# Soft-MoE block: logits of the un-normalised gated input in one orientation, with the inverse norms multiplied in at the slot maxima

**Trace summary.** One profiled execution on the slowest core, in us unless ns is written; L12 is line 12 of the kernel. 1 busy time (PEld: TensorE's weight loads), 2 busy tenths in 40 slices (PEclk: granted clock), 3 DMA queues, 4 the chain that ended last, 5 costly groups with the idle time before them and its releaser, 6 DMA issues.

```text
span 131.1 us, 1997 instructions
## 1 busy us (share of the span) xinstructions
PE 108.6 (83%) x688; PEld 85.1 (65%) x688; DVE 86.4 (66%) x225; ACT 70.3 (54%) x133; POOL 55.8 (43%) x40
## 2 busy tenths in 40 slices
PE   0992743599464989999996999999999999999991
PEld 0781621376343778775685876878767767899991
DVE  2488999998999978739925216999975764000331
ACT  3335553999874775143695011679955939801100
POOL 7120099999999999899920021040000000000000
PEclk9999686557999999999999999999999999999999
DMA  3839999400000000000000000000000000000022
GB/s 109 258 90 345 352 290 295 149 0 0 0 5 0 2 0 0 5 0 0 0 5 0 0 0 0 2 0 0 5 0 0 0 0 0 5 0 0 9 71 80
DMA packets 7980, 6.81 MB, mean 52 GB/s; under 512 B 786, under 2 KB 6692, under 8 KB 7972
## 3 DMA queue, kind: packets, MB, share of 16 engines
q1 hardware_dynamic: 7808, 6.63, 16.9%
q10 hardware_dynamic: 164, 0.07, 0.2%
HBM read 6.18 MB, written 0.52 MB: 51 GB/s over the span
## 4 chain that ended last, share of the span: by engine, by line
PE 64%; DVE 19%; ACT 9%; issue 3%; DMA 2%; ACTq 0%; DVEq 0%
PE ps L1404 5%; PE ps L1446 5%; PE ps L1433 5%; PE ps L1413 5%; PE ps L1234 3%; PE ps L1363 3%; PE ps L1385 3%; PE ps L1237 3%; PE ps L1364 3%; DVE xqf L800 2%; DMA x_sb<-in_x_dram 2%; DVE stat L896 2%; PE ps L1300 2%; PE ps L1097 2%; PE ps L1389 2%
## 5 line engine op out<-in xcount | busy, mean ns | idle before, releaser
L501 POOL TENSOR_SCALAR permT<-slotrow,slot_id 128x1024 fp32r<-128x1024 f32 x8 | 23.7, 2977 | 0.6 <-PE ps L1237 0.6
L1083 DVE SCALAR_TENSOR_TENSOR dispT<-ps,rowsum,xn 128x128 f32<-128x128 f32 x8 | 2.8, 351 | 15.8 <-PE ps L1446 15.8
L1066 DVE TENSOR_REDUCE rowsum<-ps 128x1 f32<-128x512 f32 x16 | 11.0, 688 | 3.2 <-PE ps L1392 2.2
L691 ACT ACTIVATE hsq<-ps,rowsum 128x512 f32<-128x512 f32 x16 | 11.1, 695 | 1.6 <-DVE rowsum L1066 1.4
L491 POOL TENSOR_SCALAR perm<-iota_s,route 128x1024 fp32r<-128x1024 f32 x4 | 11.6, 2906 | 0.0
L491 POOL TENSOR_SCALAR permT<-iota_s,route 128x1024 fp32r<-128x1024 f32 x4 | 11.3, 2845 | 0.0
L1404 PEld LDWEIGHTS ps<-ident,hsq 128*128 128x128 f32 x64 | 7.9, 141 | 3.8 <-issue 1.9
L507 POOL TENSOR_TENSOR stat<-stat,neghalf 128x2 f32<-128x2 f32 x4 | 2.8, 706 | 17.3 <-DVE stat L1021 17.3
L1198 PE MATMUL ps<-ident,hr 128*128 128x128 f32 x32 | 5.1, 283 | 5.8 <-ACT hr L588 5.8
L1404 PE MATMUL ps<-ident,hsq 128*128 128x128 f32 x64 | 9.6, 273 | 0.2 <-issue 0.2
L1198 PEld LDWEIGHTS ps<-ident,hr 128*128 128x128 f32 x32 | 3.4, 140 | 7.5 <-ACT hr L588 7.4
(11 more groups left out here) (217 smaller groups left out, 291.9 us busy)
## 6 DMA issues: line engine op xcount, KB each, us to landing
wkey<-in_L_cond_w_key_dram SPq DMA_DIRECT2D x1, 2048.0 KB, 8.2
x_sb<-in_x_dram SPq DMA_DIRECT2D x2, 256.0 KB, 3.1
w_sb<-in_L_ffn_w_dram SPq DMA_DIRECT2D x2, 256.0 KB, 4.4
v<-in_L_ffn_w_dram SPq DMA_DIRECT2D x2, 256.0 KB, 9.9
out_dram<-dispT SPq DMA_DIRECT2D x4, 128.0 KB, 1.8
se<-n_L_ffn_slot_embeds_dram SPq DMA_DIRECT2D x1, 256.0 KB, 3.2
w<-in_L_cond_weight_dram ACTq DMA_DIRECT2D x1, 64.0 KB, 2.5
wr<-in_L_cond_w_recept_dram SPq DMA_DIRECT2D x1, 64.0 KB, 2.9
```

The source lines that it names most:

```text
L501: pool.tensor_scalar(permT[:, j, :], slotrow[:, :], slot_id[:, j:j + 1], None, ALU.is_equal)\
L691: act.activation(prob[:, u % PR, :], bank(u % 4), ACT.Exp, bias=rowsum[:, 0, u:u + 1], accum_out=rowsum[:, 1, u:u + 1]).then_inc(exp_ready, 1)
L1066: dve.tensor_reduce(rowsum[:, 0, u:u + 1], bank(u % 4), X, ALU.max, negate=True)\
```

**Old kernel.**

| | us |
|---|---|
| median of 3 runs | 135.52 |
| lowest and highest | 133.77 and 136.7 |
| the profiled execution's own time | 133.41 |
| its span, first to last instruction | 131.1 |

**Task.**

```python
def _L1_ffn_ref(x, gamma_x, gamma_slot, slot_embeds, w1, w2):
    def rms_norm(t, gamma):
        n = jnp.maximum(jnp.linalg.norm(t, axis=-1, keepdims=True), EPS)
        return t / n * jnp.sqrt(t.shape[-1]) * gamma
    xn = rms_norm(x, gamma_x)                     # (2, 512, 128)
    se = rms_norm(slot_embeds, gamma_slot)        # (8, 64, 128)
    logits = jnp.einsum('bsd,etd->bset', xn, se)  # 512 tokens x 512 slots per batch
    dispatch = jax.nn.softmax(logits, axis=1)     # over the tokens
    slots = jnp.einsum('bsd,bset->betd', xn, dispatch)
    h = jax.nn.gelu(slots @ w1, approximate=False)
    processed = h @ w2
    combine = jax.nn.softmax(logits.reshape(b, s, e * t), axis=-1)   # over the slots
    return jnp.einsum('bnd,bsn->bsd', processed.reshape(b, e * t, d), combine)
x = x + _L0_ffn_ref(_L0_cond_ref(x, cond_1024, L0_cond_weight), ...)
x = x + _L1_ffn_ref(_L1_cond_ref(x, itok_BxS_2_50255, cond_1024, ...), ...)
```

**Patch.** The logits are computed from the turned gated output without its norms, and in the slot orientation alone. VectorE multiplies each tile with a row of inverse norms while it takes the slot maxima, and stores the product. ScalarE subtracts the slot maximum, TensorE turns the result once, and an exponential of the turned tile gives the dispatch weights. The token maxima are taken from the turned tile plus a row of slot maxima; GpSimd adds them to the stored tile and a second exponential gives the combine weights. Rows that lie on the partitions are made from columns by turns of a broadcast column. The sums of both softmaxes come from a column of ones beside the matmuls' right-hand sides (129 columns), and the division follows afterwards. The stages of the two batches are interleaved.

```diff
-        rowsum = sb("rowsum", [P, 3, NL])
-        PR = NQ * QUAD * FC * C // S
-        prob = hsq[:, :, :, :, :].rearrange("p q a c n -> p (q a c n)").rearrange("p (r n) -> p r n", r=PR)
+        rzrow = gate
+        slotmax = sb("slotmax", [P, B, JS])
+        tokmax = sb("tokmax", [P, B, TB])
+        scratch = hsq[:, :, :, :, :].rearrange("p q a c n -> p (q a c n)").rearrange("p (r n) -> p r n", n=NS)
+        fold, smrow = scratch[:, 0:2, :], scratch[:, 2:4, :]
+        mrow = iota_s[:, :].rearrange("p (b n) -> p b n", b=B)
...
+            pool.memset(proc[:, :, :, D:D + 1], 1.0).then_inc(procone_ready, 1)
...
+            pool.memset(zn[:, :, D:D + 1], 1.0).then_inc(znone_ready, 1)
...
+            def token_norms(b):
+                c = slice(TB * b, TB * b + TB)
+                pool.wait_ge(zsum_ready, b + 1)
+                pool.tensor_scalar(stat[:, 8, c], zsum[:, c], 1e-24, None, ALU.max).then_inc(zclip_ready, 1)
                 pool.wait_ge(zclip_ready, b + 1)
-                for t in range(TB * b, TB * b + TB, 2):
-                    pool.tensor_tensor(stat[:, 9, t:t + 2], stat[:, 8, t:t + 2], neghalf[:, 0:2], ALU.pow)\
-                        .then_inc(zrms_ready, 1)
+                pool.tensor_tensor(stat[:, 9, c], stat[:, 8, c], neghalf[:, 0:TB], ALU.pow).then_inc(zrms_ready, 1)
+            def add_token_max(b):
+                pool.wait_ge(shifted_ready, JS * (b + 1))
+                pool.wait_ge(mrow_ready, b + 1)
+                for j in range(JS):
+                    pool.tensor_tensor(combP[:, b, j, :], combP[:, b, j, :], mrow[:, b, :], ALU.add)\
+                        .then_inc(drop_ready, 1)
+            def take_z_lo(b):
+                pool.wait_ge(zTh_ready, b + 1)
+                pool.tensor_tensor(zTl[:, b, :], zraw[:, S * b:S * b + S], zTh[:, b, :], ALU.subtract)                    .then_inc(zTl_ready, 1)
+            token_norms(0)
+            take_z_lo(1)
+            token_norms(1)
+            add_token_max(0)
+            add_token_max(1)
...
-            act.activation(spare[:, 1:2], ones[:, 0:1], ACT.Exp).then_inc(table_in, 1)
             for hf in range(NH):
                 act.wait_ge(eo_ready, hf + 1)
                 act.activation(eoh[:, HALF * hf:HALF * hf + HALF], bank(2 + hf), ACT.Copy).then_inc(eoh_ready, 1)
+            act.activation(spare[:, 1:2], ones[:, 0:1], ACT.Exp).then_inc(table_in, 1)
...
+            def shift(b, j):
+                act.wait_ge(slotmax_ready, JS * b + j + 1)
+                act.activation(combP[:, b, j, :], combP[:, b, j, :], ACT.Identity, bias=slotmax[:, b, j:j + 1],
+                               scale=-1.0).then_inc(shifted_ready, 1)
+            def dispatch_weights(b, i):
+                act.wait_ge(flipped, TB * b + i + 1)
+                act.activation(dispP[:, b, i, :], flip_bank(i), ACT.Exp, scale=-1.0).then_inc(disp_ready, 1)
+            def combine_weights(b):
+                for j in range(JS):
+                    act.wait_ge(drop_ready, JS * b + j + 1)
+                    act.activation(combP[:, b, j, :], combP[:, b, j, :], ACT.Exp, bias=slotmax[:, b, j:j + 1],
+                                   scale=-1.0).then_inc(comb_ready, 1)
+            def take_slots_hi(b):
+                act.wait_ge(slotT_ready, b + 1)
+                act.activation(slotsTh[:, b, :], bank(SLOTT_BANK), ACT.Copy, scale=beta[:, 2:3])\
+                    .then_inc(slotsTh_ready, 1)
+            def gelus(b):
                 for k in range(KF):
                     n = KF * b + k
                     act.wait_ge(up_ready, n + 1)
-                    act.activation(hT[:, b, k, :], bank(n % 4), ACT.Gelu).then_inc(hT_ready, 1)
-            for b in range(B):
-                act.wait_ge(down_ready, b + 1)
-                act.activation(proc[:, b, :, :], bank((6, 0)[b]).rearrange("p (j d) -> p j d", j=JS), ACT.Copy)\
-                    .then_inc(proc_ready, 1)
+                    act.activation(hT[:, b, k, :], up_bank(n), ACT.Gelu).then_inc(hT_ready, 1)
+            take_z_hi(0)
+            z_squares(0)
+            take_rzrow(0)
+            take_z_hi(1)
+            z_squares(1)
+            for j in range(JS):
+                shift(0, j)
+            take_rzrow(1)
+            for i in range(TB):
+                dispatch_weights(0, i)
+            for j in range(JS):
+                shift(1, j)
+            for i in range(TB):
+                dispatch_weights(1, i)
+            take_slots_hi(0)
+            act.activation(spare[:, 1:2], ones[:, 0:1], ACT.Gelu).then_inc(table_in, 1)
+            gelus(0)
+            take_slots_hi(1)
+            combine_weights(0)
+            gelus(1)
+            combine_weights(1)
...
+            def slot_largest(b, j):
+                dve.wait_ge(logit_ready, JS * b + j + 1)
+                dve.wait_ge(rzrow_ready, b + 1)
+                dve.tensor_tensor_reduce(combP[:, b, j, :], logit_bank(b, j), rzrow[:, b, :], 1.0, -3.0e38,
+                                         ALU.mult, ALU.max, slotmax[:, b, j:j + 1]).then_inc(slotmax_ready, 1)
+            def take_smrow(b):
+                dve.wait_ge(smrow_turned, b + 1)
+                dve.tensor_copy(smrow[:, b, :], bank(SMROW_BANK[b])).then_inc(smrow_ready, 1)
+            def token_largest(b, i):
+                dve.wait_ge(disp_ready, TB * b + i + 1)
+                dve.wait_ge(smrow_ready, b + 1)
+                if TB * b + i >= 2:
+                    dve.wait_ge(tokmax_ready, TB * b + i - 1)
+                dve.tensor_tensor_reduce(fold[:, i % 2, :], smrow[:, b, :], flip_bank(i), 1.0, -3.0e38,
+                                         ALU.subtract, ALU.max, tokmax[:, b, i:i + 1]).then_inc(tokmax_ready, 1)
+            def take_mrow(b):
+                dve.wait_ge(mrow_turned, b + 1)
+                dve.tensor_copy(mrow[:, b, :], bank(MROW_BANK[b])).then_inc(mrow_ready, 1)
+            def normalise_slots(b):
+                dve.wait_ge(slots_ready, b + 1)
+                dve.reciprocal(slotrd[:, b, 0:3], bank(SLOT_BANKS[0])[:, 0:3 * (D + 1)]
+                               .rearrange("p (j d) -> p j d", j=3)[:, :, D])
+                dve.reciprocal(slotrd[:, b, 3:4], slot_bank(3)[:, D:D + 1]).then_inc(slotrd_ready, 1)
+                dve.wait_ge(slotrd_ready, b + 1)
+                for j in range(JS):
+                    last = dve.tensor_scalar(slotn[:, b, j, :], slot_bank(j)[:, 0:D], slotrd[:, b, j:j + 1], None,
+                                             ALU.mult)
+                last.then_inc(slotn_ready, 1)
+            def take_slots_lo(b):
+                dve.wait_ge(slotsTh_ready, b + 1)
+                dve.scalar_tensor_tensor(slotsTl[:, b, :], bank(SLOTT_BANK), beta[:, 2:3], slotsTh[:, b, :],
+                                         ALU.mult, ALU.subtract).then_inc(slotsTl_ready, 1)
+            def z_sums(b):
+                dve.wait_ge(zsq_ready, b + 1)
+                dve.tensor_reduce(zsum[:, TB * b:TB * b + TB], zsq[:, b, :].rearrange("p (t d) -> p t d", t=TB), X,
+                                  ALU.add).then_inc(zsum_ready, 1)
...
-            for u in range(NL + LAG):
-                if u == 3:
-                    clip_norm(1)
-                if u == 4:
-                    normalise(1)
-                if u == 7:
-                    take_zn_lo(1)
-                if 2 <= u < NL + 2:
-                    v = u - 2
-                    dve.wait_ge(exp_ready, v + 1)
-                    dve.reciprocal(rowsum[:, 2, v:v + 1], rowsum[:, 1, v:v + 1]).then_inc(den_ready, 1)
-                    if is_dispatch(v):
-                        dve.wait_ge(den_ready, v + 1)
-                        dve.tensor_scalar(prob[:, v % PR, :], prob[:, v % PR, :], rowsum[:, 2, v:v + 1], None,
-                                          ALU.mult).then_inc(prob_ready, 1)
-                if u < NL:
-                    dve.wait_ge(logit_ready, u + 1)
-                    dve.tensor_reduce(rowsum[:, 0, u:u + 1], bank(u % 4), X, ALU.max, negate=True)\
-                        .then_inc(max_ready, 1)
-                v = u - LAG
-                if v >= 0 and not is_dispatch(v) and v % 2 == 0:
-                    b, i = v // (JS + TB), v % (JS + TB) - JS
-                    dve.wait_ge(probT_ready, v + 1)
-                    dve.tensor_copy(combP[:, b, :, P * i:P * i + P],
-                                    bank(4).rearrange("p (j n) -> p j n", j=JS)).then_inc(combP_ready[0], 1)
-                if u == 15:
-                    take_slots(0)
-            take_slots(1)
+            slot_largest(0, 0)
+            slot_largest(0, 1)
+            z_sums(1)
+            slot_largest(0, 2)
+            slot_largest(0, 3)
+            normalise(1)
+            for j in range(JS):
+                slot_largest(1, j)
+            take_smrow(0)
+            for i in range(TB):
+                token_largest(0, i)
+            take_smrow(1)
+            take_mrow(0)
+            normalise_slots(0)
```

(244 more changed lines are left out.)

82 lines of the change are left out of this document (30 added, 52 removed).

**Outcome.** New time over old: 0.9385, so faster.

The changed kernel takes 127.23 us (median of 4 runs, 125.51 to 129.23) against 135.56 us for the kernel before (133.77 to 136.7) on the same chip: 8.3 us less, a ratio of 0.9385 with a 95% interval of 0.922 to 0.955. In a later set of runs the same pair gave 0.9362 (0.9279 to 0.9445). Some executions of any kernel here take one to three per cent longer than its others; the ratios leave them out, the medians keep them. The profiled execution took 125.51 us, with a span of 123.5 us.

The account below looks back on a forecast made before the run. TensorE was taken to bound the kernel from the gather's end to 108.6 us. 7.7 us less TensorE work, minus 2.5 us of gaps and 0.3 us at the end, gave 4.9 us off 135.5: 130.3 us, range 126.5 to 134.5.

Parts of the forecast that it names:

- the main mechanism: Between gather and 108.6 us: TensorE bounds the kernel, so less TensorE work shortens it, about 7.7 us net.
- The net of TensorE work: Logits to down projection: logit matmuls, turns and sums removed, rows, slot turns and narrow matmuls added; about 7.7 us less.
- the turns and sums of the norms: On TensorE: eight turns of normalised tokens and eight small squared-sum matmuls go, about 2.5 us at a turn's price.
- it would all leave the path: From gather's end to 108.6 us, TensorE busy 27.22 of 27.40 us: work removed leaves the path unless hand-overs open gaps.
- The gaps: TensorE waits from hand-overs over two batches, mostly before dispatch sums and before slots are turned: about 2.5 us given back.
- The Exp load: Before the gather: moving the Exp table load behind the gather's copies may give some tenths of a us more.
- Gelu and Exp tables in turn: Near the end: alternating Exp and Gelu may expose some 1.28 us table loads, though the down projection covers them.
- the reciprocal behind the last matmul: At the kernel's end: a reciprocal after the last matmul adds 0.3 us.
- The way to end slower: Both batches: fused multiply-and-maximum at twice 0.687 us adds 11 us to VectorE, which paces; 138.5 us, chance of slower 0.07.

**Why the prediction was right, and which terms were mis-sized.**

**The forecast and the outcome.** The forecast was 130.3 us with a range of 126.5 to 134.5 us; the kernel took 127.23 us, 3.1 us less than forecast and near the low end of the range. The direction and the main mechanism were right, and the gain was put too small.

**The cause.** The kernel is 8.3 us faster (127.23 against 135.56 us) mainly because the logits of each batch are computed and passed through the engines in one orientation instead of two. The stretch from the first logit matmul to the first up matmul fell from 27.48 to 21.13 us. TensorE's busy time there fell from 27.30 to 20.22 us, VectorE's from 22.23 to 16.78 us, and ScalarE's from 19.23 to 13.50 us. With each logit tile computed twice in the changed kernel, and no other engine touched, this stretch grew from 21.0 to 26.6 us, the price of the 24 added matmuls to a tenth, and the time from 125.45 to 131.53 us. The projections and the combination behind it gave 0.97 us back (19.80 to 20.77 us), mostly for turns of slots that moved there. A further 2.0 us came from the gather, where turns of normalised tokens and small summing matmuls no longer stand between its matmuls, and 1.1 us from the Exp table load.

**The net of TensorE work was right.** The prediction priced 24 logit matmuls, half the turns, and the turns and sums of the norms at 11.5 us, the new rows, slot turns and narrow slots matmuls at 3.8 us, and forecast 7.7 us less. From the first value matmul to the last combine matmul, first before and then after the change, the profile shows 60.90 and 52.55 us of TensorE, 8.35 us less (length of the stretch, then busy time of TensorE's matmuls and weight loads, VectorE, ScalarE and GpSimd):

```profile
66.25:128.44 62.19, 60.90 (x409) 49.86 (x408) 30.87 (x74) 31.80 (x66) 2.98 (x5) 1.00 0.02 7
```
```profile
67.00:120.72 53.72, 52.55 (x409) 47.63 (x408) 28.29 (x78) 33.39 (x52) 14.19 (x16) 1.00 0.03 7
```

The largest part of the 0.65 us between is the turns and sums of the norms: put at about 2.5 us, they took 3.0 us in the kernel before's chain (1.19 us for the turns of the normalised tokens, 1.84 us for the sums). At a turn's 0.11 us, sixteen of them would have been 1.8 us; each of the eight summing matmuls stands in the trace as two records.

**That it would all leave the path was right for the whole change, and wrong as a reason.** The prediction argued that, with TensorE busy for 27.22 of 27.40 us, what leaves it leaves the path. With 3.7 us of logit matmuls left out of the kernel before, and nothing else changed, the stage lost only 1.4 us (27.1 to 25.7 us) and the time 1.2 us. In one part of that stage, 83.0 to 91.4 us, VectorE had 8.06 of 8.40 us as well as TensorE's 8.22 us, and once matmuls were gone the chain of waits there ran over VectorE and ScalarE, 81.84 to 91.36 us in that run. The change took 5.4 us from VectorE and 5.7 us from ScalarE at the same time, and in the kernel so relieved the same kind of matmul is worth its full price: 24 of them put back cost 5.6 us. So these runs put the full gain down to the relief of the other two engines, which no run gave to the kernel before by itself. The prediction did not count it as a condition.

**The gaps were put at 2.5 us; they are 1.2 us.** The two largest lie where the prediction put them, 0.4 us before the first batch's slots matmuls and 0.5 us before its slots are turned; 0.3 us stand before its down projection. The prediction followed the hand-overs with each 512-wide pass at its recorded duration, near 0.69 us. Passes in a row start closer together than that. Start and duration of the fused maxima (multiply and maximum in one pass, L1099) in the changed kernel's timeline, and four exponentials in one row:

```profile
86.20 2.06 ACT L750 ACTIVATE wkey<-ps 128x512 f32<-128x512 f32 x4 [0.54 <-PE ps L1485]
...
86.42 0.69 DVE L1099 CUSTOM_DVE_ANT_0 wval<-ps,gate 128x512 f32<-128x512 f32 x1
...
87.03 0.69 DVE L1099 CUSTOM_DVE_ANT_0 wval<-ps,gate 128x512 f32<-128x512 f32 x1
...
87.64 0.69 DVE L1099 CUSTOM_DVE_ANT_0 wval<-ps,gate 128x512 f32<-128x512 f32 x1
```

The starts are 0.61 us apart, the records 0.69 us long; the exponentials have records of 0.60 us and take 2.06 us for four, 0.49 us between starts. What this made of the miss of 1.3 us is an estimate from these rows, and no run isolates it. On the way to the first wait lie the four exponentials, 2.06 us where four passes of 0.69 us make 2.76 us. On the way to the second lie two copies on VectorE, 0.08 us shorter each. That is 0.9 us; the rest is open. The fused maxima held up neither wait: VectorE was idle for 1.03 us before the first of those two copies. The Trainium skill has such an overlap in the page "Perfetto Trace Analysis", section "Optimizing Scalar/DVE Operations": the write-acknowledgement part of an instruction's profiled latency overlaps with the next instruction. The trace agrees that neighbouring records overlap, by 0.08 us on VectorE and 0.11 us on ScalarE; which part of the instruction overlaps it does not show.

**The Exp load was "some tenths"; it is 1.1 us.** The kernel before had it between the gate's sigmoids and the copies that the gather waits for. Put back there in the changed kernel, it made TensorE wait 1.10 us before the gather; moved away in the kernel before, it took the same 1.1 us from that stretch.

**Gelu and Exp tables in turn cost the path nothing**, as forecast. With the tail in the old order and one pair of these loads less, the stretch of the projections and the combination was longer, 22.2 against 20.8 us, because the second up projection waited 1.6 us for its operand. TensorE waited for none of the loads in the changed kernel.

**The end.** The forecast 0.3 us for the reciprocal behind the last matmul measured 0.2 us of the chain. The way to end slower, a fused maximum at twice the plain one's time, did not come: 0.686 us against 0.687 us.

The account closes. From the first value matmul to the last combine matmul TensorE has 8.35 us less work and 0.1 us less idle time (1.29 us before, 1.1 us of it behind the Exp load; 1.17 us after), and the end is 0.1 us longer: 8.35 us, which is what the two profiled executions differ by from the first value matmul on. Against the forecast, 0.65 us of the 3.1 us come from the TensorE work, 1.3 us from the gaps, some 0.8 us from the Exp load, and the rest from the end and from 0.2 us of idle time in the kernel before's logits that the change removed. The median's 8.3 us has an interval of about 6 to 10.6 us, so the tenths are to be read from the traces and not from it.

**What to carry to other kernels.**

Here a full TensorE told what an added matmul costs, and not what a removed one gives. Look part by part, not over the whole stage, for a second engine that is nearly as busy (VectorE had 96% of 8.4 us here, and 81% of the stage), and count on the gain only if the change relieves it too. Some was lost even where VectorE had only four fifths, to a hand-over from ScalarE. When hand-overs are followed, take the distance between starts of neighbouring records, not the record's length. A table load belongs where the engine has nothing waiting behind it, and the stretch between two named events of a trace settled a microsecond here that the medians could not.

**What was unexpected of the hardware.**

- A ScalarE table load takes 1.28 us, and the next instruction starts 0.01 us behind it: 68.26 to 69.54 us and 69.55 us in the kernel before. The Trainium skill, page "ScalarE: Activation LUTs", section "What ACT_TABLE_LOAD costs", adds a drain of about 1.38 us to every switch; no such time stands between the sigmoids, the load and the next activation here, and the measurement decides.
- GpSimd takes 1.28 us for a 128x512 fp32 add and 1.04 us for a power over four columns, against 0.69 us for a 512-wide pass of VectorE; TensorE waited for neither here.
- A column of ones beside the operand is free here: the 32 combine matmuls with 129 columns took 1.78 + 5.38 us in the chain of the changed kernel, those with 128 columns 7.16 us in the kernel before.
